# Moving a token shift across partitions in three transfers instead of two

## The diff under test

The shift's first transfer, of 127 rows (partitions 0 to 126 to 1 to 127), is split in two, of 112 rows and of 15 rows. The transfer of the row on partition 127 stays. VectorE's wait counts three transfers a shift, 48, where it counted two, 32. Source, destination and bytes are the same.

```diff
                     if ff and p == 1:
                         need(sp, staged_in, ff_index(l, b) * 2 + 2)
-                        sp.dma_start(xs[1:128, 1, :, :], staged[0:127, :, :]).then_inc(xs_in, 16)
+                        sp.dma_start(xs[1:113, 1, :, :], staged[0:112, :, :]).then_inc(xs_in, 16)
+                        sp.dma_start(xs[113:128, 1, :, :], staged[112:127, :, :]).then_inc(xs_in, 16)
                         sp.dma_start(xs[0:1, 1, 1:BT, :], staged[127:128, 0:BT - 1, :]).then_inc(xs_in, 16)
                     if a:
...
                     if ff and p == 2 and slot == 2:
-                        need(dve, xs_in, phi * 32 + 32)
+                        need(dve, xs_in, phi * 48 + 48)
                         for t in range(BT):
                             nc.vector.bn_stats(stats[:, t, :], xs[:, :, t, :]).then_inc(stat, 1)
```

## The program it belongs to

```python
def shift_tokens(t):
    a, s = jnp.split(t, 2, -1)
    s = jnp.pad(s, ((0, 0), (1, 0), (0, 0)))[:, :-1]
    return jnp.concatenate([a, s], -1)

def ffn_layer(x, g, bln, W1, b1, W2, b2):
    mu = x.mean(-1, keepdims=True)
    var = ((x - mu) ** 2).mean(-1, keepdims=True)
    xn = (x - mu) / jnp.sqrt(var + 1e-05) * g + bln
    hg = xn @ W1 + b1
    a, gate = jnp.split(hg, 2, -1)
    return a * jax.nn.gelu(gate, approximate=False) @ W2 + b2

for i in range(DEPTH):                       # DEPTH = 6
    x = attn_layer(shift_tokens(x), Wqkv[i], q_scale[i], k_scale[i], Wo[i]) + x
    x = ffn_layer(shift_tokens(x), ln_g[i], ln_b[i], W1[i], b1[i], W2[i], b2[i]) + x
```

## The kernel as it stood

| what | value |
|---|---|
| time, median of 3 runs | 6007.92 us (6006.31 to 6008.05) |
| the profiled execution: time, span | 6016.27 us, 6014.3 us |
| TensorE busy (matmul) | 5498.8 us, 91% |
| VectorE busy | 4315.4 us, 72% |
| ScalarE busy | 4082.8 us, 68% |
| GpSimd busy | 2765.6 us, 46% |
| DMA queue of SyncE | 76.74 MB, 4.5% of 16 engines' span |
| mean granted clock of TensorE | 0.957 |

### Its profile

One profiled execution on the slowest core, in us unless ns is written; L12 is line 12 of the kernel. 1 busy time (PEld: TensorE's weight loads), 2 busy tenths in 40 slices (PEclk: granted clock), 3 DMA queues, 4 the chain that ended last, 5 costly groups with the idle time before them and its releaser, 6 DMA issues. The chain is left out here.

```text
span 6014.3 us, 154805 instructions
## 1 busy us (share of the span) xinstructions
PE 5498.8 (91%) x57658; PEld 3896.3 (65%) x57658; DVE 4315.4 (72%) x6698; ACT 4082.8 (68%) x7766; POOL 2765.6 (46%) x2459
## 2 busy tenths in 40 slices
PE   8887996799999999999997888799999999999997
PEld 3223332677777777777776322677777778777775
DVE  7875645677777777777775886777777777777774
ACT  5774654577777777777774577577777777777774
POOL 1101100565656665556663110666556566555662
PEclk8997997899999999999999899899999999999998
DMA  0000000100000000000000000100000000000000
GB/s 12 1 1 5 2 1 9 32 18 15 18 16 15 22 15 21 14 19 16 17 20 10 4 1 1 35 16 17 18 14 19 17 16 22 14 18 16 16 20 16
DMA packets 128105, 87.16 MB, mean 14 GB/s; under 512 B 32596, under 2 KB 121200, under 8 KB 127320
## 3 DMA queue, kind: packets, MB, share of 16 engines
q1 hardware_dynamic: 127320, 76.74, 4.5%
HBM read 68.96 MB, written 1.05 MB: 12 GB/s over the span
## 5 line engine op out<-in xcount | busy, mean ns | idle before, releaser
L1742 POOL TENSOR_TENSOR cross<-raw,tab_b 128x512 f32<-128x512 f32 x768 | 999.2, 1325 | 291.7 <-ACT raw L1612 288.8
L732 DVE TENSOR_REDUCE arena<-PS 128x1 f32<-128x512 f32 (+3 forms) x1408 | 837.6, 648 | 252.5 <-PE PS L550 162.1
L1748 POOL CAST kT_b<-kT 128x512 bf16<-128x512 f32 x384 | 300.0, 781 | 1317.5 <-ACT kT L1666 1317.5
L683 ACT ACTIVATE arena<-PS 128x1024 f32<-128x1024 f32 (+1 forms) x704 | 656.4, 968 | 324.0 <-PE PS L573 238.5
L1841 DVE TENSOR_TENSOR oT<-PS,rec_den 128x288 f32<-128x288 f32 (+1 forms) x768 | 326.4, 425 | 637.2 <-ACT rec_den L1646 637.2
L1812 DVE TENSOR_TENSOR rot<-PS,tab_a 128x512 f32<-128x512 f32 x768 | 522.5, 686 | 233.0 <-PE PS L1491 142.7
L1460 PE MATMUL PS<-qT,kT 64*128 64x96 f32 x8448 | 659.3, 286 | 0.0
L1612 ACT COPY raw<-PS 128x512 f32<-128x512 f32 x768 | 448.0, 591 | 287.7 <-PE PS L1491 247.3
L1638 ACT ACTIVATE PT<-PS 128x576 f32<-128x576 f32 (+1 forms) x768 | 468.9, 611 | 254.3 <-PE PS L1460 243.3
L1828 DVE TENSOR_TENSOR rot<-rot,cross 128x1024 f32<-128x1024 f32 x384 | 611.7, 1593 | 13.3 <-POOL cross L1742 11.3
L550 PE MATMUL PS<-k_parts,q_parts 32*128 32x512 f32 (+3 forms) x1408 | 505.4, 509 | 92.7 <-DVE arena L732 78.3
(11 more groups left out here) (255 smaller groups left out, 12972.2 us busy)
## 6 DMA issues: line engine op xcount, KB each, us to landing
w_qk<-in_w_pairs SPq DMA_DIRECT2D x196, 128.0 KB, 2.1
w_v<-in_w_pairs SPq DMA_DIRECT2D x100, 128.0 KB, 2.2
w_o<-in_w_out_pairs SPq DMA_DIRECT2D x192, 64.0 KB, 1.8
xs<-staged SPq DMA_DIRECT2D x24, 254.0 KB
w<-in_L_ffn_W SPq DMA_DIRECT2D x12, 341.0 KB
q_parts<-max_rows SPq DMA_DIRECT2D x192, 2.0 KB
raw<-in_c_E SPq DMA_DIRECT2D x2, 896.0 KB, 4.5
w<-in_L_ffn_W SPq DMA_DIRECT2D x24, 64.0 KB
```

Of the source, the lines that this page charges most:

```text
L683: nc.scalar.activation(PT[u % 4].rearrange("p (a n) -> p a n", a=2)[:, :, first_q:512], PS[:, 2 * (u % 2):2 * (u % 2) + 2, first_q:512], A ...
L732: nc.vector.tensor_reduce(maxima[:, 2 * m + h, qt, kh:kh + 1], bank[:, 0:keys_of(qt, kh)], AX.X, ALU.max).then_inc(bank_free, 1)
L1742: nc.gpsimd.tensor_tensor(dst[:, :, :, o:o + 32], src[:, :, :, other:other + 32], tab[:, :, o:o + 32].unsqueeze(2).broadcast_to([128, 8, 2 ...
```

## Expected

The prediction put VectorE's wait for the shift at each window section's end on the path that sets the end. Cutting 13.7 to 4.0 us saves 9.7 us twice, 19.4 us, added issues hidden: 5988 us forecast, range 5982 to 5993.

## Measured

New time over old: 0.9957, so close to no change.

| | before | after |
|---|---|---|
| time, median | 6007.92 us (6005.31 to 6013.44) | 5980.4 us (5972.32 to 5992.2) |
| ratio, 95% interval | | 0.9957 (0.9945 to 0.9968) |
| the profiled execution: time, span | 6016.27 us, 6014.3 us | 5989.49 us, 5987.5 us |
| mean granted clock of TensorE | 0.957 | 0.959 |

The change makes the kernel faster by 26 us, 19 to 33 us by the interval. 5988 us was forecast, with 5982 to 5993 as the range.

What follows compares the result with a forecast made beforehand.

Steps and rivals of the forecast that it cites:

- The main cause: Last shift of each window section: VectorE's wait, with no attention left, lies on the path; 9.7 us away, twice, 19.4 us.
- One engine for 127 rows: Shift's first transfer: DMA share 0.06 at 19 GB/s means one engine of 16; 112 rows, a multiple of 16, spread over all.
- the 15 rows: Shift's second transfer, 30 KB: may stay on one engine, an estimated 1.5 us, overlapped with the next issue.
- Only two of the 24 shifts count: VectorE waits at each section's last shift only; the other 22 are hidden, GpSimd's earlier release from w_qk waits counted as nothing.
- The size of the wait: At each section's last shift: three issues, about 1.9 us, plus 2.1 us to land, make 4.0 us in place of 13.7.
- The half-granted clock after the wait: After each section's last wait, the clock (0.52) may recover a little sooner; at most 2 us a tail, not counted.

## Afterwards

### Why the prediction was right in its main cause, and short in its size

**The main cause.** The kernel took 26 us less (19 to 33 by the interval), and some 21 us of it have one cause. The 127-row transfer kept no more than one of 16 DMA engines busy, and VectorE waits for it only twice: at the last shift of each of the two window sections, where no attention is left to run beside it. There VectorE waited 15.1 us, and waits 4.6 us after the change; the two waits went from 30.1 to 9.2 us in total, 20.9 us, and TensorE's waits for the tile that VectorE makes from it went from 39.8 to 18.8 us. With the three transfers at these two shifts alone and the other 22 as before, the kernel took 5983.31 us beside 6006.17 us, a ratio of 0.9966 (0.9954 to 0.9978), which is 20.4 us. The other 5 us or so come at least in part from the 22 shifts inside the layers; that is below.

**One engine for 127 rows: right.** The prediction read it from a DMA share of 0.06, one sixteenth, at 19 GB/s through the whole wait, and from 128 KB that land in 2.1 us elsewhere. The changed kernel moves the 112 rows at a share of 0.74 and lands them in 2.6 us. It took 112 rows to spread because 112 is a multiple of 16; that is enough, but it is not needed. In one kernel with the rows split at other places, 126 rows moved at a share of 0.50 and 156 GB/s and 119 rows at 0.44, while 113 rows stayed at 0.07 and 19 GB/s, and 31 rows, a quarter of the bytes, went on alone at 0.06 to 0.08 after the 96 rows beside them and made VectorE's wait 7.31 us, where it is 4.57 us behind 112 and 15 rows. The Trainium skill, "DMA: Bandwidth & Descriptors", section "Why a DMA increments its semaphore by 16 and not by 1", has the rule: the number of engines is the largest one up to 16 that divides the slowest dimension (other than 1) of both source and destination. By that rule 127, 113 and 31 rows, primes, have one engine, 126 have 14, 119 have 7 and 96 and 112 have 16; the shares in this trace agree as far as they reach: 0.50 and 0.44, means over 1.5 us, need at least 8 and at least 7 engines. It gives the 15 rows 15 engines, where the prediction left them on one; no window here separates them from the 112.

**Only two of the 24 shifts count: right for the larger part, and the step that missed most.** The prediction put the 22 shifts inside the layers at nothing, because TensorE waits for GpSimd's share of w_qk only twice. Those two waits stayed, 18.8 us before and after, but TensorE gained there by another way. In each of six traces this is the stretch from the issue of the first shift of a section to that of the eleventh, in us, and TensorE's waits for the attention output `oT` over the whole span:

| kernel | first section | second section | sum | waits for `oT` |
|---|---|---|---|---|
| before | 1798.83 | 1804.85 | 3603.68 | 71.0 |
| split at the section ends alone | 1796.85 | 1805.75 | 3602.60 | 70.4 |
| the change | 1795.75 | 1800.83 | 3596.58 | 64.7 |
| the change, second profile | 1794.73 | 1800.73 | 3595.46 | 64.5 |
| split inside the layers alone | 1795.81 | 1801.08 | 3596.89 | 64.9 |
| split everywhere, at other places | 1795.86 | 1801.67 | 3597.53 | 64.7 |

The two kernels that keep the 127 rows in the layers take 3603.1 us on the mean, the four traces without them 3596.6 us: 6.5 us less, and 5.1 us between the nearest two. Here are the four windows of before and of after; the granted clock is 1.00 in each, so TensorE's clock is not the reason:

```profile
1296.43:3095.26 1798.83, 1740.85 (x20897) 1405.43 (x20894) 1347.24 (x1887) 1312.66 (x2743) 1077.61 (x946) 1.00 0.06 17
3988.00:5792.85 1804.85, 1743.48 (x20897) 1408.63 (x20895) 1346.64 (x1887) 1313.14 (x2743) 1076.22 (x946) 1.00 0.06 17
```

```profile
1291.13:3086.88 1795.75, 1739.89 (x20897) 1403.85 (x20894) 1347.14 (x1887) 1311.91 (x2743) 1085.09 (x946) 1.00 0.06 17
3977.62:5778.45 1800.83, 1740.85 (x20898) 1405.49 (x20897) 1347.10 (x1887) 1312.35 (x2743) 1083.76 (x946) 1.00 0.06 17
```

The timeline shows one way for it. Some 16 us after a shift that left at 2014.32 in the kernel before, GpSimd waits 2.61 us for w_qk. Its next cast then starts 0.14 us ahead of a multiplication on VectorE, and the multiplication takes 1.55 us; TensorE waits 1.45 us for `oT`:

```profile
2029.95 0.73 POOL L1723 TENSOR_TENSOR w_qk_high<-w_qk,ones 128x256 fp32r<-128x256 f32 x1 [2.61 <-DMA w_qk<-in_w_pairs]
...
2032.65 0.61 POOL L1748 CAST kT_b<-kT 128x512 bf16<-128x512 f32 x1 [1.17 <-ACT kT L1666]
2032.79 1.55 DVE L1835 TENSOR_TENSOR rot<-rot,inv_norm 128x1024 f32<-128x1024 f32 x1
...
2036.30 0.72 PE L1472 MATMUL PS<-PT,V 128*64 128x96 f32 x12 [1.45 <-DVE oT L1841]
```

In the changed kernel the same shift leaves at 2008.57. GpSimd does not wait, the multiplication starts 0.07 us ahead of the cast and takes 1.23 us, and TensorE waits 0.92 us; its matmul starts 21.65 us after the shift, where it was 21.98 us:

```profile
2027.03 1.23 DVE L1836 TENSOR_TENSOR rot<-rot,inv_norm 128x1024 f32<-128x1024 f32 x1
2027.10 1.63 POOL L1749 CAST kT_b<-kT 128x512 bf16<-128x512 f32 x1 [2.20 <-ACT kT L1667]
...
2030.22 0.72 PE L1473 MATMUL PS<-PT,V 128*64 128x96 f32 x12 [0.92 <-DVE oT L1842]
```

The same happens at eight shifts: the multiplication takes 1.55 us at each in the kernel before and with the split at the ends alone, and 1.22 or 1.23 us at each in the change, in its second profile and with the split inside the layers alone. Eight times 0.33 us are 2.6 of the 6.5 us; where the rest arises isn't shown, nor is how the wait for w_qk turns the order of the two instructions round.

**The size of the wait: a term 1.5 us too small.** The prediction added 1.9 us for three issues and 2.1 us for a landing, 4.0 us a shift, and so took 9.7 us off each wait. Measured from the first issue to VectorE's start are 3.23 us at the last shift, and 10.5 us came off each wait. The landing time of the profile counts from the issue's start, not its end, and the last transfer is the smallest: its issue began 1.51 us after the first and it landed 1.7 us later (median). Adding the landing behind the last issue's end counted its 0.55 us twice; the rest of the difference is mainly a landing of 1.7 us in place of 2.1 us. The term was 19.4 us and should have been 20.9 us.

**The half-granted clock after the wait: small, and rightly left out.** From the last shift's issue to the final addition of its section it was 39.4 and 40.5 us before and is 29.5 and 28.5 us in the profile after. That is 21.9 us, of which 20.9 are the waits; about 1 us is left for everything else in the two tails, TensorE's clock after the pause among it.

**The sum, and what the times leave open.** The waits at the ends and the stretches inside the layers make 20.9 and 6.5 us, 27.4 us. The kernel's time fell by 26 us (19 to 33), and in a second comparison of the same change by 25 us (16 to 33), ratio 0.9959 (0.9945 to 0.9973). The forecast counted 19.4 us, so it is luck that the changed kernel still came out at the low end of its range: two terms were short, by 1.5 us and by some 5 us, and the only thing named that could fill the room below the forecast was TensorE's clock after the wait, which brought about 1 us. How much of the 6.5 us reaches the end of the kernel isn't settled by the times. With the three transfers at the 22 shifts inside the layers alone the kernel took 6002.25 us, a ratio of 0.9995 (0.9986 to 1.0005): 3 us less, somewhere between 8 less and 3 more. Single executions scatter by more than that, and much of it lies outside the layers. The start of the window sections, after the blocks of full attention, was reached at these times (the copy to x_keep: duration in ns, first and last start in us), first before, then with the change at the section ends alone:

```profile
L1204 DVE COPY x_keep<-x_tok x2: 2045/2045/2045, 1070.9 to 3762.9; 128x2048 f32<-128x2048 f32 x2
```

```profile
L1204 DVE COPY x_keep<-x_tok x2: 2043/2044/2045, 1050.7 to 3732.4; 128x2048 f32<-128x2048 f32 x2
```

1070.9 and 1050.7 us for the same instructions: 20 us between executions, ahead of the first line that differs. The granted clock goes with it, 0.88 over the first 1050 us before and 0.90 in the other. In the profile after it is 1062.8 us, so of the 26.8 us between the spans of before and after, 8.1 us lie ahead of that point. The other way, the changed kernel lost 6.2 us between the last two shifts of the first section, at a granted clock of 0.93 where it was 0.99:

```profile
3095.26:3263.85 168.59, 154.54 (x1851) 122.90 (x1850) 110.85 (x164) 110.99 (x232) 82.17 (x75) 0.99 0.05 14
```

```profile
3086.88:3261.63 174.75, 161.57 (x1851) 128.29 (x1850) 110.90 (x164) 110.97 (x232) 83.89 (x75) 0.93 0.05 14
```

In the second section the same stretch took 172.01 us before and 171.59 us after. In the first it took 173.73 and 173.84 us in the other two traces with all 24 shifts split, and 170.38 and 168.16 us with only the ends or only the layers split. Whether the change has a hand in this loss is open.

### What to carry to other kernels

Look at the DMA share during a wait for a transfer: here a share of one sixteenth at some 20 GB/s was a single engine, and what helped was to cut the rows at a number with a large divisor up to 16 (112 and 15 at the last shift; 126 and 1 moved well inside the layers), with the same bytes. Price it first by the places where something waits for it, not by how often it is issued: 2 of 24 shifts gave 20.9 of some 26 us. But don't put the others at nothing because no engine on the critical path waits for them directly. Around the other shifts the same work became 6.5 us shorter, part of it through VectorE, which TensorE does wait for. A landing time counts from the issue's start, so transfers issued in a row end at the last start plus its landing.

### What the runs showed of the hardware that was not expected

- A transfer on one engine also holds the queue that issued it. Behind 127 rows the issue of one row of 1.8 KB took 4.1 us (median); behind 112 and 15 rows it took 0.55 us. It takes a large transfer: behind 31 rows, on one engine as well, the issue took 0.52 us. Ahead of w_qk this made landings of up to 12.3 us, where the most is 6.1 us after the change.
- The changed kernel's times spread over 20 us (5972 to 5992) and those of before, in a later comparison, over 22 us (5996 to 6018), and the longer executions have the lower mean granted clock (0.961 at 5996.15 us, 0.956 at 6018.16 us). In one set of executions of the kernel before, the spread had been 8 us, which makes a small effect look better measured than it is.
- VectorE and GpSimd slow each other, and which of the two is slowed can turn on 0.2 us. With GpSimd's cast starting 0.14 us first, VectorE's multiplication took 1.55 us and the cast 0.61 us; with the multiplication starting 0.07 us first they took 1.23 and 1.63 us. The order of the two was read at one shift, the two durations of the multiplication at eight.
